# First chunk of a selective scan in turns: dx of three groups through one bank, later weights loaded behind block 1's rows

**Profiler page.** The page is one execution under the profiler, slowest core; times in us unless marked ns, Lnnn a source line. Parts: engine busy times, 40 slices in busy tenths (PEclk is TensorE's granted clock), DMA queues, the critical chain, the costliest instruction groups (busy, mean ns, idle before and its releaser), DMA issues.

```text
span 1854.0 us, 26281 instructions
## 1 busy us (share of the span) xinstructions
PE 1624.7 (88%) x7052; PEld 830.2 (45%) x7052; DVE 1763.7 (95%) x2060; ACT 1503.9 (81%) x3113; POOL 1714.5 (92%) x649
## 2 busy tenths in 40 slices
PE   6657689998998999889898989989899998988999
PEld 3213244444444444444444444444444444444465
DVE  5999999999999999999999999999999999999951
ACT  4776889888898988889898888979888897988643
POOL 1999999999999999999999999999999999999910
PEclk9767799999999999999999999999999999999999
DMA  6655565655656565554747556574665657475200
GB/s 211 138 137 139 118 154 140 157 129 138 152 107 174 131 166 128 141 141 108 181 116 170 140 129 146 111 185 118 165 143 127 137 118 190 99 167 136 63 7 18
DMA packets 150070, 249.07 MB, mean 134 GB/s; under 512 B 22432, under 2 KB 47264, under 8 KB 149408
## 3 DMA queue, kind: packets, MB, share of 16 engines
q1 hardware_dynamic: 145456, 231.09, 51.0%
q0 software_dynamic: 4464, 16.25, 4.6%
HBM read 188.01 MB, written 42.99 MB: 125 GB/s over the span
## 4 chain that ended last, share of the span: by engine, by line
DVE 35%; PE 18%; issue 17%; POOL 16%; ACT 7%; DMA 2%; SPq 1%; DVEq 0%; POOLq 0%; ACTq 0%
DVE decay L1395 15%; POOL hs L1470 10%; DVE hs L1382 9%; DVE hs L1395 7%; POOL hs L1482 4%; PE bank L914 3%; PE bank L962 3%; ACT decay L1203 3%; PE y_ps L998 2%; PE bank L984 2%; POOL z_dt L1450 2%; PE bank L918 1%; DMA b_rep<-bc_scratch 1%; DVE silu L1282 1%; PE bank L979 1%
## 5 line engine op out<-in xcount | busy, mean ns | idle before, releaser
L1470 POOL TENSOR_TENSOR hs<-dx_rep,b_rep 128x2048 f32<-128x2048 f32 x255 | 1188.9, 4678 | 43.1 <-DVE hs L1411 40.0
L1395 DVE TENSOR_TENSOR_SCAN decay<-decay,state,hs 128x512 f32<-128x512 f32 x640 | 791.5, 1270 | 4.9 <-ACT decay L1203 3.9
L1203 ACT ACTIVATE decay<-dt_rep,a_sb 128x512 f32<-128x512 f32 x1024 | 692.5, 685 | 20.6 <-DVE dx_rep L1409 1.8
L1395 DVE TENSOR_TENSOR_SCAN hs<-decay,state,hs 128x512 f32<-128x512 f32 x384 | 485.8, 1265 | 1.3 <-ACT decay L1203 0.8
L1482 POOL TENSOR_TENSOR hs<-hs,c_rep 128x1024 f32<-128x1024 f32 x192 | 476.5, 2482 | 6.0 <-ACT state L1217 5.8
L1382 DVE TENSOR_TENSOR hs<-decay,c_rep 128x1024 f32<-128x1024 f32 x320 | 383.7, 1199 | 0.0
L998 PE MATMUL y_ps<-hs,nsum 128*32 128x512 f32 x2048 | 292.2, 645 | 53.5 <-POOL hs L1482 44.8
L914 PE MATMUL bank<-xn_t,w_in_sb 128*128 128x512 f32 x512 | 252.6, 622 | 10.3 <-DVE silu L1282 3.5
L962 PE MATMUL bank<-w_i_sb,x_t 128*128 128x512 f32 x492 | 249.6, 631 | 8.2 <-DVE silu L1282 6.9
L984 PE MATMUL bank<-w_o_sb,r_t 128*128 128x256 f32 x944 | 217.0, 383 | 4.7 <-ACT r_t L1186 2.7
L984 PEld LDWEIGHTS bank<-w_o_sb,r_t 128*128 128x128 f32 x944 | 178.8, 191 | 56.2 <-issue 28.5
(11 more groups left out here) (170 smaller groups left out, 1823.9 us busy)
## 6 DMA issues: line engine op xcount, KB each, us to landing
dx_rep<-rep_scratch SPq DMA_DIRECT2D x252, 256.0 KB, 4.7
dt_rep<-rep_scratch SPq DMA_DIRECT2D x252, 256.0 KB, 7.6
b_rep<-bc_scratch SPq DMA_DIRECT2D x256, 64.0 KB, 4.0
c_rep<-bc_scratch SPq DMA_DIRECT2D x256, 64.0 KB, 2.4
rep_scratch<-z_dt SPq DMA_DIRECT2D x64, 256.0 KB, 2.6
rep_scratch<-e_dt SPq DMA_DIRECT2D x64, 256.0 KB, 2.7
e_dt<-z_dt POOLq DMA_DIRECT2D x31, 512.0 KB, 4.6
xin<-in_u SPq DMA_DIRECT2D x16, 512.0 KB, 4.1
```

The costliest lines, as they stand in the source:

```text
L1203: nc.scalar.activation(decay[:, j, :], dt_rep[m % 2][:, j, :], ACT.Exp, scale=a_sb[:, J * s + j:J * s + j + 1]).then_inc(decay_ready, 1)
L1395: v.tensor_tensor_scan(hs[s % 4][:, j, :] if kept else decay[:, j, :], decay[:, j, :], hs[s % 4][:, j, :], state[:, b, n:n + 1], ALU.mult, ...
L1470: nc.gpsimd.tensor_tensor(hs[s % 4][:], dx_rep[m % 2][:], b_rep[:, k, :].unsqueeze(1).to_broadcast([P, J, T]), ALU.mult).then_inc(input_re ...
```

**Old kernel.**

| | value |
|---|---|
| median of 3 runs | 1857.03 us (1853.15 to 1858.28) |
| the profiled execution, its own time | 1855.82 us |
| span of its profile | 1854.0 us |
| PE busy | 1624.7 us, 88% |
| VectorE (DVE) busy | 1763.7 us, 95% |
| ScalarE (ACT) busy | 1503.9 us, 81% |
| GpSimd (POOL) busy | 1714.5 us, 92% |

**Computes.**

```python
def _ssm_forward(u, W_in, b_in, W_x, b_x, W_dt, b_dt, A_log, D, W_out, b_out):
    x, z = split(u @ W_in.T + b_in, 2)                  # 512 channels each
    delta_raw, B_ssm, C_ssm = split(x @ W_x.T + b_x)    # 16, 16, 16
    delta = softplus(delta_raw @ W_dt.T + b_dt)
    A = -exp(A_log)                                     # 512 x 16
    # for each time step:
    #   h = h * exp(delta * A) + x * delta * B ;  y = sum over states of h * C
    y = (y + x * D) * silu(z)
    return y @ W_out.T + b_out
x = u + _ssm_forward(layernorm(u), ...)
x = x + ffn(layernorm(x))       # top 2 of 4 experts, shared Wi and Wo with LoRA of rank 4
```

**Patch.** It acts on the first chunk alone.

- Loads: the first rows come in two halves, the front weights (identity, the half of `w_in` that gives x, a bias) have a semaphore of their own, and `lora_b` and `b_out` another. The other later weights are issued behind the loads of block 1's rows in chunk 0.
- First normalisation: VectorE normalises row tiles 2 and 3, ScalarE tiles 0 and 1.
- Second chunk's normalisation: its statistics, its root and its Newton steps run ahead of chunk 0's scans, not in them. The rates of decay are computed during the first projections.
- Block 1's sum and product of delta move from VectorE to GpSimd.
- Block 0, step 0: each group in turn has its delta copied by ScalarE, its dx multiplied by B on VectorE directly from PSUM, and its scan; ScalarE copies dx out for the later steps. The dx of group 0 is spread into the last decay bank, and that of groups 1 to 3 into y's bank, one after the other. GpSimd's product of step 1 goes by groups.

```diff
--- before.py
+++ after.py
@@ -378,8 +378,10 @@
 
 FIRST["act"] = [[[x for x in part if x not in ("D2 pre", "D3 pre")] for part in row] for row in SIDE["act"]]
 LATER = {(1, 0): ["D2 main"], (1, 2): ["D3 main"], (2, 1): ["L1 main"]}
-SECOND = dict(SIDE, act=[[[x for x in part if x != "L1 main"] + LATER.get((s, j), []) for j, part in enumerate(row)]
-                         for s, row in enumerate(SIDE["act"])])
+SECOND = dict(SIDE, act=[[[x for x in part if x not in ("L1 main", "R1 pre")] + LATER.get((s, j), []) for j, part in enumerate(row)]
+                         for s, row in enumerate(SIDE["act"])],
+              dve=[[[x for x in part if x not in LN1] for part in row] for row in SIDE["dve"]],
+              pool=[[[x for x in part if x not in LN1] for part in row] for row in SIDE["pool"]])
 
 
 def tables(c):
@@ -612,8 +614,14 @@
         ln2_mean, dt_rest = sem("ln2_mean"), sem("dt_rest")
         first_exp, first_log, first_delta, first_dx, first_filled, first_input = (sem(n) for n in (
             "first_exp", "first_log", "first_delta", "first_dx", "first_filled", "first_input"))
+        xin_first, first_spread, first_kept = sem("xin_first"), sem("first_spread"), sem("first_kept")
+        w_front, w_raw = sem("w_front"), sem("w_raw")
         WARM = 14
         NEWTON_STEPS = 4
+
+        def dx_bank(j):
+
+            return y_ps[:] if j else decay[:, J - 1, :]
 
         def vector_products(c, s, h):
 
@@ -693,15 +701,25 @@
 
         raw_lora = hs[2][:].rearrange("p a t -> p (a t)").rearrange("p (a t) -> p a t", a=2)
         raw_b_out = hs[3][:, 0, 0:D]
-        first_loads = ((w_in_sb[:], w_in), (ident[:], ident_in), (b_in_sb[:], b_in), (high_z[:], b_in[:, M:2 * M]),
-                       (w_x_sb[:], w_x), (b_x_sb[:], b_x), (hs[1][:, 0, :], w_dt), (b_dt_sb[:], b_dt),
-                       (a_sb[:], a_log), (d_sb[:], d_skip), (nsum[:], nsum_in))
-        later_loads = ((raw_lora, lora_b), (w_out_sb[:], w_out), (w_ga_sb[:], w_ga), (tri[:], tri_in),
-                       (b_g_sb[:], b_g), (raw_b_out, b_out), (w_i_sb[:], w_i), (w_o_sb[:], w_o))
+        front_loads = ((ident[:], ident_in), (w_in_sb[:, :, 0:DI], w_in[:, :, 0:DI]), (b_in_sb[:], b_in))
+        first_loads = ((w_x_sb[:], w_x), (b_x_sb[:], b_x), (hs[1][:, 0, :], w_dt), (b_dt_sb[:], b_dt), (a_sb[:], a_log),
+                       (high_z[:], b_in[:, M:2 * M]), (d_sb[:], d_skip), (nsum[:], nsum_in),
+                       (w_in_sb[:, :, DI:2 * DI], w_in[:, :, DI:2 * DI]))
+        raw_loads = ((raw_lora, lora_b), (raw_b_out, b_out))
+        later_loads = ((w_out_sb[:], w_out), (w_ga_sb[:], w_ga), (tri[:], tri_in),
+                       (b_g_sb[:], b_g), (w_i_sb[:], w_i), (w_o_sb[:], w_o))
+
+        def wait_front(eng):
+
+            eng.wait_ge(w_front, 16 * len(front_loads))
 
         def wait_first(eng):
 
             eng.wait_ge(w_first, 16 * len(first_loads))
+
+        def wait_raw(eng):
+
+            eng.wait_ge(w_raw, 16 * len(raw_loads))
 
         def wait_later(eng):
 
@@ -709,11 +727,15 @@
 
         @block.sync
         def _(sp):
-            sp.dma_start(xin[:], u[0].rearrange("(t p) d -> p t d", p=P)).then_inc(xin_loaded, 16)
+            rows = u[0].rearrange("(t p) d -> p t d", p=P)
+            sp.dma_start(xin[:, 0:2, :], rows[:, 0:2, :]).then_inc(xin_first, 16)
+            sp.dma_start(xin[:, 2:4, :], rows[:, 2:4, :]).then_inc(xin_loaded, 16)
+            for dst, src in front_loads:
+                sp.dma_start(dst, src).then_inc(w_front, 16)
             for dst, src in first_loads:
                 sp.dma_start(dst, src).then_inc(w_first, 16)
-            for dst, src in later_loads:
-                sp.dma_start(dst, src).then_inc(w_later, 16)
+            for dst, src in raw_loads:
+                sp.dma_start(dst, src).then_inc(w_raw, 16)
 
             def load_rep(c, m):
 
@@ -751,6 +773,8 @@
                 back = [(loaded[i], 128 * c - (64 if pair == 0 else 0)) for loaded in (dt_loaded, dx_loaded) for i in range(2)]
                 waits(*back, (dx_ready, 2 * c + pair + 1))
                 for i in (1, 0) if isinstance(c, int) and c == 0 and pair == 0 else range(2):
+                    if isinstance(c, int) and c == 0 and pair == 0 and i == 0:
+                        sp.wait_ge(first_dx, 1)
                     for kind, src in ((1, z_dt), (0, e_dt)):
                         sp.dma_start(rep_dram[kind, 2 * pair + i], src[:, i, :]).then_inc(rep_stored[2 * pair + i], 16)
 
@@ -786,6 +810,9 @@
 
                         waits(*past(m), (rep_stored[m + 1], 32 * (c + 1)))
                         load_rep(c, m + 1)
+                    if isinstance(c, int) and c == 0 and s == 1:
+                        for dst, src in later_loads:
+                            sp.dma_start(dst, src).then_inc(w_later, 16)
                     if "pre" in parts and s == 2 and (not isinstance(c, int) or c + 2 < NC):
 
                         src = chunk_rows(u, c + 2)
@@ -845,19 +872,31 @@
 
             def spread_first():
 
-                for kind, ready, src in ((0, first_delta, e_dt), (1, first_dx, z_dt)):
-                    pe.wait_ge(ready, 1)
-                    for j in range(J):
-                        if kind == 1:
-                            pe.wait_ge(dt_loaded[0], 16 * (j + 1))
-                        for n in range(4):
-                            mm = pe.matmul(decay[32 * n:32 * n + 32, j, :], ident[:, 32 * j:32 * j + 32], src[:, 0, :],
-                                           start=True, stop=True)
-                        mm.then_inc(first_filled, 1)
+                def spread(dst, src, j):
+                    for n in range(4):
+                        mm = pe.matmul(dst[32 * n:32 * n + 32, :], ident[:, 32 * j:32 * j + 32], src[:, 0, :],
+                                       start=True, stop=True)
+                    return mm
+
+                pe.wait_ge(first_delta, 1)
+                spread(decay[:, 0, :], e_dt, 0).then_inc(first_filled, 1)
+                pe.wait_ge(first_dx, 1)
+                spread(dx_bank(0), z_dt, 0).then_inc(first_spread, 1)
+                spread(decay[:, 1, :], e_dt, 1).then_inc(first_filled, 1)
+                spread(dx_bank(1), z_dt, 1).then_inc(first_spread, 1)
+                spread(decay[:, 2, :], e_dt, 2).then_inc(first_filled, 1)
+                for j in (2, 3):
+                    if j == 2:
+                        pe.wait_ge(first_input, 1)
+                        pe.wait_ge(dx_loaded[0], 16)
+                        spread(decay[:, 3, :], e_dt, 3).then_inc(first_filled, 1)
+                    pe.wait_ge(first_input, j)
+                    pe.wait_ge(dx_loaded[0], 16 * j)
+                    spread(dx_bank(j), z_dt, j).then_inc(first_spread, 1)
 
             pe.wait_ge(zeroed, 1)
             warm(WARM)
-            wait_first(pe)
+            wait_front(pe)
 
             def wait_scans(b):
 
@@ -913,6 +952,8 @@
                     for k in range(KD):
                         mm = pe.matmul(ps[:], w_in_sb[:, k, col:col + P], xn_t[odd][:, k, :], start=k == 0, stop=k == KD - 1)
                 elif letter == "C":
+                    if isinstance(c, int) and c < 0:
+                        wait_first(pe)
                     for k in range(M):
                         needs("B", k)
                         mm = pe.matmul(ps[:], w_x_sb[:, k, :], x_t[odd][:, k, :], start=k == 0, stop=k == M - 1)
@@ -987,6 +1028,8 @@
             def sum_states(c, s, odd):
 
                 m, k = divmod(s, KG)
+                if isinstance(c, int) and c == 0 and s == 0:
+                    pe.wait_ge(dx_loaded[0], 64)
                 if k == 0:
                     at_least(pe, gated_ready, M * c + m)
                 if s in POOL_STEPS:
@@ -1002,9 +1045,10 @@
                     pe.matmul(y_ps[:], skip[:, m, :], x_t[odd][:, m, :], start=False, stop=False, skip_group_check=True)
 
             def body(c, par, parts):
-                if isinstance(c, int) and c == 0:
+                if isinstance(c, int) and c == 1:
                     wait_later(pe)
                     pe.wait_ge(weights_split, 3)
+                if isinstance(c, int) and c == 0:
                     pe.wait_ge(skip_ready, 1)
                 for s in range(STEPS):
                     for job in side("pe", c, s, 0, parts):
@@ -1038,11 +1082,16 @@
                 act.wait_ge(first_exp, 1)
                 nc.scalar.activation(e_dt[:, 0, :], e_dt[:, 0, :], ACT.Ln, bias=1.0).then_inc(first_log, 1)
 
-            def keep_first():
-
-                for j in range(J):
-                    act.wait_ge(first_filled, j + 1)
-                    nc.scalar.copy(dt_rep[0][:, j, :], decay[:, j, :]).then_inc(dt_loaded[0], 16)
+            def keep_first(j):
+
+                act.wait_ge(first_filled, j + 1)
+                nc.scalar.copy(dt_rep[0][:, j, :], decay[:, j, :]).then_inc(first_kept, 1)
+                act.wait_ge(first_kept, j + 1)
+
+            def keep_dx(j):
+
```

(93 more changed lines are left out.)

**Estimate beforehand.** GpSimd, hardly stopping from about 40 us, was taken to bound the kernel: 4.0 us (head's 1.5 included) plus 1.0 for Newton operations makes 5.0, with VectorE's lead 5.4, hence 1851.6 us, range 1847.5 to 1855.5.

**Outcome.** The edit hardly moved the run time (-0.23%).

| | before | after |
|---|---|---|
| median | 1856.94 us (20 runs, 1853.15 to 1860.47 and one of 2062.35) | 1851.39 us (20 runs, 1849.41 to 1855.32) |
| ratio | | 0.9977, 95% interval 0.9971 to 0.9983 |
| the profiled execution | 1855.82 us | 1854.14 us |
| its span | 1854.0 us | 1852.2 us |

The ratio leaves out the one slow run of 2062.35 us. It is worth 4.3 us (0.0023 x 1857). The change is 0.23% faster, under the 0.3% that the prediction took as its bound. The profiled execution of after is among its slower ones, so the two spans differ by 1.8 us only; where the 4.3 us lie has to be read from the parts of the traces.

A forecast was written before the change was run, and what follows sets the result against it.

The forecast's parts named there:

- the 0.3% that the prediction took as its bound: Whole kernel: chances 0.44 faster by over 0.3%, 0.50 within it, 0.06 slower.
- the head comes 1.5 us earlier, since half the normalising moves to VectorE: First chunk up to the first delta: two of four normalisations move and half the rows load first, 1.5 us.
- the turns give the rest of 4.0 us, that is 2.5: First chunk, block 0: group turns end GpSimd's last quarter product near 41.0 us, not 44.96; 4.0 us including the head's 1.5.
- the Newton operations leave, 1.0 us, and VectorE, which sheds the statistics, doesn't hold this back: GpSimd, 51.70 to 52.69 us: four Newton operations leave, 1.0 us; VectorE sheds statistics, gains more and holds nothing back.
- the later weights move to where they harm nobody: Later weights' loads move into a stretch with DMA work, but their users come one chunk later; no gain counted.
- VectorE's extra lead saves GpSimd another 0.4 us: After the head: VectorE's extra lead may save a little of GpSimd's later waits, taking 5.0 us to 5.4 us.

**Why the prediction was right in its time, and where its steps missed.**

**The measured outcome.** The change took the kernel from 1856.94 to 1851.39 us, ratio 0.9977 (0.9971 to 0.9983), 4.3 us. The cause is that the first chunk's scans on VectorE and the products of dx and B on GpSimd, which is busy almost without a break from about 40 us on, start earlier: GpSimd's product for step 3 in the first chunk starts 3.60 us earlier in the profiled pair (49.09 against 52.69). Three parts add up to it: 0.90 us up to the first delta (28.63 against 29.53), 1.71 us from there to the product of step 2 (13.69 against 15.40; with the second chunk's statistics still among the scans it is 14.62), and 0.99 us from step 2 to step 3 (6.77 against 7.76). With the first block handled as before, without turns, the kernel took 1853.69 us (ratio 0.9985); with the second chunk's normalisation back among the scans it took 1854.12 us (0.9988). A fourth part takes nothing away by itself but keeps the rest from being lost: with the later weights alone issued in the head again, the ratio was 0.9999.

**The time, 1851.6 us forecast.** It was met, and so was the range. The forecast gain of 5.4 us set against a median that was 0.1 us higher than that of the 20 runs agrees with the difference of medians (5.5 us) better than with the ratio (4.3 us); the sum behind it was too large by about 1 us. That the forecast lies 0.2 us from the measured median is partly luck: of its terms the turns were too large, and the saving from VectorE's extra lead was not seen.

**Step: the head comes 1.5 us earlier, since half the normalising moves to VectorE.** Mis-sized in the profiled pair, 0.90 us, and limited by another thing than the forecast thought. The rows were ready 2.1 us earlier (8.66 against 10.77), but the transposes waited for TensorE's warming products and began only 0.6 us earlier (10.31 against 10.92). The other 0.3 us came behind them: the two products for the first deltas took 1.22 us before, at a granted clock of 0.50 from 26 to 28 us, and 0.74 after, at 1.00. The warming products ended anywhere from 9.09 to 10.48 us in the seven executions that had all 28 of them in a changed head, and the first delta followed the transposes by 18.3 us in every changed kernel but the one with weights in front. In these seven without the one with the weights alone in front, the lead at the first delta was 0.90, 1.44, 2.29, 1.44, 1.87 and 1.06 us, 1.5 on average: the size holds as a mean, by luck. With 18 warming products in place of 28 the transposes started at 8.95, released by the rows.

**Step: the turns give the rest of 4.0 us, that is 2.5.** Too large: 1.71 us in the profiled pair, and with the turns alone undone the stretch from delta to GpSimd's product for step 2 was 15.35 us, as before (15.40), against 13.3 to 13.7 with them. The forecast had the fourth product end at 39.1 us, its copy at 39.7 and GpSimd's last quarter product at 41.0; they ended at 40.35, 41.03 and 42.37, of which 0.6 us is the later first delta. Its own terms do not give its times exactly: from the first exponential's end at 31.9, with 0.61 us a product, 1.26 a scan and 1.22 for the product with C, the fourth product ends at 38.7, or at 39.3 if the first product starts only then; and 39.7 plus a quarter of 4.5 is 40.8. The forecast counted product and scan on VectorE and left out the chain through one bank: product on VectorE, copy on ScalarE, spreading on TensorE, and only then the next product. Two of these turns waited for TensorE, 0.62 and 0.28 us; the second of these waits stood only in the profiled execution of after, where the granted clock was 0.50 from 38 to 42 us, and is missing in the four others with the same turns and no statistics between them (13.3 to 13.4 us). And a quarter product on GpSimd takes 1.27 us and not a quarter of 4.5 (1.13). The Trainium skill, PSUM — Partial Sum Buffer, section "PSUM bank collisions raise a hardware error", wants two engines' accesses to the same quarter of a bank (32 of its partitions) guarded from each other, reads too. The copy of the second group's dx keeps to that: it began at 34.40, behind VectorE's product from the same bank, which ended at 34.31; what would happen otherwise no run here shows.

**Step: the Newton operations leave, 1.0 us, and VectorE, which sheds the statistics, doesn't hold this back.** The term was right, 0.99 us, and it was 7.76 us again between the two products when the second chunk's normalisation alone went back. The second half was too strong, as the statistics count too. In that run 1.39 us of statistics on VectorE stood before the fourth product, and from the first delta to step 2 it took 14.62 us, against 13.3 to 13.7 with the normalisation in the head; a second kernel with the normalisation among the scans took 14.63. So with the normalisation left there, the turns would have given only 0.8 us (15.40 to 14.62), and beside the turns pulling it ahead is worth 1.9 to 2.3 us up to step 3, not 1.0; the forecast's 2.5 us for the turns had the absence of the statistics in it without saying so.

**Step: the later weights move to where they harm nobody.** This step failed. The forecast saw their new place only as a risk, which did not show (0.9988 with the normalisation put back, whether the weights came late or in the head), and did not see what the old one would have cost. Pulling the second chunk's normalisation ahead puts that chunk's rows into the head's chain: statistics on VectorE, root on ScalarE, and behind the root, in ScalarE's order, the eviction of B, C and delta. With the weights in front these rows land at 22.56 instead of 15.74, and the eviction comes at 25.50 instead of 22.82. The first delta came at 31.88 instead of 28.63, although that execution's transposes were 0.7 us earlier than after's. TensorE came out of the gap slower, with 1.22 us for two products that took 0.74, at a granted clock of 0.50 against 1.00. With the normalisation put back as well, the rows landed just as late and the head did not wait; the ratio was 0.9988, the same as with late weights and the normalisation put back. So the weights' place is worth nothing alone, and the pulled-ahead normalisation alone would cost: ratios 0.9999 against 0.9988, whose intervals overlap, but 3.4 us at the first delta of the two traces (31.88 against 28.47). Only together do they give 0.9977. The Trainium skill, PSUM — Partial Sum Buffer, section "Engine vs sequencer instructions", calls the queue of ScalarE strictly first in, first out; the trace of the kernel with the weights alone in front agrees, as the eviction at 25.50, whose products had ended at 22.05, stood behind a root that waited 5.20 us.

**Step: VectorE's extra lead saves GpSimd another 0.4 us.** Not seen. From step 2 to chunks 4 and 5 the lead grew by 0.5 us in after, less than the 0.99 of the Newton operations. A needless 1.38 us on VectorE in chunk 0 took 0.5 to 1.0 us of lead, and a needless 1.27 us on GpSimd took 0.8 to 1.2, each against single executions of four other kernels. GpSimd counts nearly in full, VectorE partly.

**What stays open.** The lead does not reach the end unchanged. In the profiled execution of after it was 3.1 us in chunk 6 and 1.8 from chunk 8 on; with the extra work on GpSimd it was 3.6 and then 4.6, and 6.25 at the end. These steps fall where the loop of chunks 3 to 10 starts its second turn, and in the last chunk (and in one execution, by 3 us, where the loop begins). They differ from one execution to the next as much as the whole parts above, and what decides them was not found. Whether fewer warming products make the kernel faster is open too: ratio 0.9982 (0.9973 to 0.9991).

**What to carry to other kernels.**

When work of a later stage is pulled ahead into idle time, ask what its inputs wait for, and what stands behind it in the same engine's order, in its old place and in its new one: here 1.39 us of statistics would have stood before the last turn, and a load that had 24 us of slack in the kernel before (landed at 20.42, used at 44.76) came onto the chain, and only moving 2.6 MB of unhurried weights behind it made the pull pay. Cut a chain that ends at a busy engine into stretches between landmarks and compare those from kernel to kernel; a single execution's total hides parts of 1 us. And turns through one buffer cost the whole round of its users, not the longest of them.

**What the runs showed of the hardware.**

- The same 28 warming products of TensorE took 7.85 us in one execution and 9.23 us in another, both with a granted clock of 1.00 in the first 10 us. The cause was not found.
- The granted clock of TensorE was 0.50 from 26 to 28 us in the profiled execution of before and 1.00 in that of after, though TensorE had done the same in the stretch just ahead: one product of 0.47 us in the 2.7 us since the projections ended (at 23.39 and 22.78). The next two products of 128x512 took 1.22 us in before, from 26.08, and 0.74 us in after, from 25.47.
- At the second turn of the loop GpSimd waited with nothing in the profile to release it, for 0.58 to 2.13 us in seven of the nine traces; in the kernel before and the one with fewer warming products it did not. The timeline of after:

```profile
794.25 4.53 POOL L1548 TENSOR_TENSOR hs<-dx_rep,b_rep 128x2048 f32<-128x2048 f32 x1 [1.58 <-issue]
```

and that of the kernel with the extra product on GpSimd:

```profile
792.86 9.05 POOL L1548 TENSOR_TENSOR hs<-dx_rep,b_rep 128x2048 f32<-128x2048 f32 x2 [0.58 <-issue]
```

Between neighbouring chunks elsewhere in the loop the scans are 108.4 us apart in every kernel; from chunk 6 to chunk 8 they took 217.8 to 220.4 us, a spread of 2.6 us.
